# Non-local attention block: the third query block's exponentials and theta's last low part moved in the tick schedule

### What does this kernel compute?

```python
x_theta = conv1x1(x, w1, b1).reshape(B, -1, C_MID)      # 2304 x 128
x_phi   = conv1x1(x, w2, b2).reshape(B, C_MID, -1)      # 128 x 2304
x_g     = conv1x1(x, w3, b3).reshape(B, -1, C_MID)      # 2304 x 128
att = softmax(einsum('bnc,bcm->bnm', x_theta, x_phi), axis=-1)
y   = einsum('bnm,bmc->bnc', att, x_g).reshape(B, C_MID, H, W)
return x + conv1x1(y, w4, b4)
```

### Which lines change?

The third query block's exponentials go from ticks 12, 13 and 14 to 13, 14 and 15; those of the first two blocks stay at 3 to 5 and 6 to 8. The low part of theta's sixth chunk (GpSimd) goes from tick 12 of the fifth step to tick 3 of the sixth, behind that tick's `pt_lo`.

```diff
-    EXP_AT = {unit_tick[UNITS * (q + 1) - 1] + 1 + p: (q, p) for q in range(GROUP) for p in range(PARTS)}
+    EXP_FROM = (3, 6, 13)
+    EXP_AT = {EXP_FROM[q] + p: (q, p) for q in range(GROUP) for p in range(PARTS)}
+    assert all(EXP_FROM[q] > unit_tick[UNITS * (q + 1) - 1] for q in range(GROUP))
+    LATE_THETA = 3
...
-                        if t == at:
+                        if t == at and s != SPLIT_STEP:
                             rest_of_theta(n + 1, c)
+                    if s == SPLIT_STEP + 1 and t == LATE_THETA and not last:
+                        rest_of_theta(n + 1, STEPS - 1)
                     if s == SPLIT_STEP and not last:
                         for c in PHI_AT.get(t, ()):
                             rest_of_phi(n + 1, c)
```

### What does the profiler show before the change?

The page is one execution under the profiler, slowest core; times in us unless marked ns, Lnnn a source line. Parts: engine busy times, 40 slices in busy tenths (PEclk is TensorE's granted clock), DMA queues, the critical chain, the costliest instruction groups (busy, mean ns, idle before and its releaser), DMA issues.

```text
span 1324.6 us, 23234 instructions
## 1 busy us (share of the span) xinstructions
PE 1270.7 (96%) x7632; PEld 1233.8 (93%) x7632; DVE 1023.3 (77%) x2266; ACT 897.1 (68%) x2024; POOL 798.3 (60%) x616
## 2 busy tenths in 40 slices
PE   7799999999999999999999999999999999999996
PEld 7699999999999998999989999899999999988986
DVE  6777788778877787787878877787788877887882
ACT  4576676767666676677667766677667766666774
POOL 2267575666656666666656767567575675744444
PEclk9899999999999999999999999999999999999998
DMA  5557547664486445845557556656656565466453
GB/s 155 166 138 192 155 108 208 166 187 120 122 234 181 133 131 150 245 133 142 151 150 214 148 154 163 174 160 166 164 152 182 151 192 157 108 191 155 108 124 104
DMA packets 134679, 209.79 MB, mean 158 GB/s; under 512 B 22945, under 2 KB 79265, under 8 KB 134561
## 3 DMA queue, kind: packets, MB, share of 16 engines
q1 hardware_dynamic: 106976, 167.84, 47.3%
q10 hardware_dynamic: 27584, 40.46, 10.2%
HBM read 57.21 MB, written 37.75 MB: 72 GB/s over the span
## 4 chain that ended last, share of the span: by engine, by line
PE 70%; DVE 16%; POOL 7%; issue 2%; DMA 2%; ACT 1%; SPq 1%; ACTq 0%; DVEq 0%
PE ps_s L440 11%; PE ps_s L441 11%; PE ps_s L442 11%; PE ps_y L440 9%; PE ps_y L442 8%; PE ps_y L441 8%; DVE quads L805 7%; DVE prob L776 5%; PE ps_t L562 5%; PE ps_s L448 4%; POOL pt_lo L419 4%; POOL phi_lo L401 2%; DVE pt_lo L798 1%; DMA xc<-x 1%; PE ps_o L440 1%
## 5 line engine op out<-in xcount | busy, mean ns | idle before, releaser
L419 POOL TENSOR_TENSOR pt_lo<-prob,pt_hi 128x512 fp32r<-128x512 f32 x432 | 556.0, 1292 | 391.2 <-ACT pt_hi L715 390.8
L776 DVE TENSOR_SCALAR_CACHE_REDUCE prob<-ps_s 128x768 f32<-128x768 f32 x432 | 408.9, 948 | 121.1 <-PE ps_s L442 60.7
L639 ACT ACTIVATE prob<-prob,neg_max 128x768 f32<-128x768 f32 x432 | 401.7, 930 | 87.3 <-DVE neg_max L782 84.7
L440 PE MATMUL ps_y<-pt_hi,g 128*128 128x384 f32 x864 | 334.4, 387 | 25.9 <-POOL pt_lo L419 19.8
L715 ACT ACTIVATE pt_hi<-prob 128x512 fp32r<-128x512 f32 x432 | 271.3, 628 | 76.1 <-DMA prob<-quads 75.5
L711 ACT ACTIVATE pt_hi<-ps_t 128x256 fp32r<-128x256 f32 x432 | 164.3, 380 | 215.6 <-PE ps_t L562 207.5
L440 PE MATMUL ps_s<-phi_hi,th_hi 128*128 128x384 f32 x864 | 298.9, 346 | 6.2 <-DVE prob L776 4.9
L442 PE MATMUL ps_y<-pt_hi,g 128*128 128x384 f32 x864 | 295.8, 342 | 0.0
L441 PE MATMUL ps_y<-pt_lo,g 128*128 128x384 f32 x864 | 295.3, 342 | 0.0
L441 PE MATMUL ps_s<-phi_lo,th_hi 128*128 128x384 f32 x864 | 292.3, 338 | 0.0
L442 PE MATMUL ps_s<-phi_hi,th_lo 128*128 128x384 f32 x864 | 291.8, 338 | 0.0
(11 more groups left out here) (90 smaller groups left out, 1335.4 us busy)
## 6 DMA issues: line engine op xcount, KB each, us to landing
prob<-quads SPq DMA_DIRECT2D x384, 144.0 KB, 3.4
prob<-quads SPq DMA_DIRECT2D x480, 72.0 KB, 2.0
prob<-quads ACTq DMA_DIRECT2D x288, 72.0 KB, 3.4
xc<-x SPq DMA_DIRECT2D x48, 384.0 KB, 5.2
g_rows<-g_stage SPq DMA_DIRECT2D x48, 384.0 KB, 4.3
g<-g_rows SPq DMA_DIRECT2D x48, 384.0 KB, 5.8
res<-x SPq DMA_DIRECT2D x48, 384.0 KB, 4.3
out<-res ACTq DMA_DIRECT2D x47, 384.0 KB, 4.1
```

What stands on the lines that cost most here:

```text
L419: nc.gpsimd.tensor_tensor(ring_moved(pt_lo, k), moved_pair(s, k), ring_moved(pt_hi, k).bitcast(F32), ALU.subtract).then_inc(lo0_ready, 1)
L440: nc.tensor.matmul(dst, w_pair[0], x_pair[0], start=begin, stop=False)
L639: nc.scalar.activation(prob[:, s % 2, q, cols], prob[:, s % 2, q, cols], ACT.Exp, bias=neg_max[:, s % 2, q:q + 1], accum_out=part_sum[:, s ...
L776: nc.vector.tensor_scalar(prob[:, s % 2, q, part * 2 * UNIT:(part + 1) * 2 * UNIT].rearrange("p (u c) -> p u c", u=2), ps_s[:, at:at + 2, ...
```

### How fast was the old version?

| what | value |
|---|---|
| time, median of 3 runs | 1326.47 us (1325.11 to 1326.93) |
| the profiled execution: its time, and its span | 1326.49 us, 1324.6 us |
| TensorE matmul busy | 1270.7 us (96%) |
| VectorE busy | 1023.3 us (77%) |
| ScalarE busy | 897.1 us (68%) |
| GpSimd busy | 798.3 us (60%) |
| mean granted TensorE clock | 0.994 |
| exponentials (L639), 432 | 401.7 us busy, 930 ns each, idle before 87.3 us, of it 84.7 for the maximum (L782) |
| pt_lo on GpSimd (L419), 432 | 556.0 us busy, 1292 ns each, idle before 391.2 us |
| th_lo on GpSimd (L392), 48 | 49.1 us busy, 1023 ns each |
| weighing matmuls (L440, ps_y) | idle before 25.9 us, of it 19.8 for pt_lo (L419) |

### What did the forecast say?

TensorE was taken to bind, busy 1270.7 of 1324.6 us. 1.0 + 0.96, about 2.0 us per image, was cut to 1.4; 7 x 1.4 = 9.8 us off 1326.5 gave about 1317 us, range 1310 to 1325.

### Did it help?

The kernel now needs 0.54% less time.

| | before | after |
|---|---|---|
| median of the runs | 1325.31 us (6 runs, 1323.92 to 1326.93) | 1318.14 us (6 runs, 1316.44 to 1320.38) |
| ratio after to before, 95% interval | | 0.9946 (0.9933 to 0.9959) |
| profiled execution: time, span | 1326.49, 1324.6 us | 1317.96, 1316.1 us |

What follows compares the result with a forecast made beforehand.

Steps and rivals of the forecast that it cites:

- The exponentials: Sixth step, third block: exponentials a tick later let the rounding go ahead of ScalarE's 1.59 us wait; TensorE's 0.96 us vanishes.
- the other 40 steps: Steps outside the sixth ones with a successor, where ScalarE was said not to wait long.
- new waits for VectorE: Part of the 2.0 us per image turns into waits for VectorE, saturated there and already costing 0.6 us; 1.4 us left.
- Theta: Fifth to sixth step: low part leaves GpSimd's chain (1.07 us), so VectorE starts the score copies about 1.0 us sooner.
- The fear: Later exponentials delay the next step's first transpose, 0.15 us in each of 40 steps, ending near 1329 us; slower 0.08.
- 1.4 us per image: Gain taken for the fifth and sixth step of each of seven images, from about 2.0 us less new VectorE waits.

### Why was the prediction right in direction and range, and what it missed?

Forecast: 1317 us (1310 to 1325), 9.5 us below the 1326.5 of before. Measured: 1318.14 us against 1325.31, 7.2 us faster, ratio 0.9946 (0.9933 to 0.9959).

**The main cause of the gain is the exponentials' later tick.** With them alone the kernel was 4.9 us faster (ratio 0.9963, 0.9951 to 0.9975), with theta's part alone 2.2 us (0.9984, 0.9976 to 0.9993), with both 7.4 us in the same series (2.2 + 4.9 = 7.1). The parts act in different steps and add up. The later exponentials win because the rounding of the next pair no longer stands behind a wait for VectorE's maximum: TensorE's waits for `pt_lo` fell from 19.8 to 9.8 us.

**The exponentials, mechanism right.** The prediction said that ScalarE's first exponential of the third block, waiting 1.59 us for VectorE's maximum, holds the rounding of the next pair behind it, so that GpSimd and then TensorE wait, 0.96 us for TensorE. Moved behind that rounding, the exponential's wait fell to 0.53 us in the same place and TensorE's 0.96 us wait was gone; with theta's part alone both were unchanged, 1.59 and 0.96 us. ScalarE takes its instructions in order here: the rounding behind the waiting exponential started at 366.78 us, behind the exponential that began at 365.84; with the exponential a tick later the rounding went first, at 363.15 against 364.31 us. The Trainium skill, "TensorE: Matmul & The Clock Gate", section "Architectural detail: the array is 16× 32×32, not 1× 128×128", says of ScalarE and VectorE that their queues are strictly first in, first out; this trace agrees for ScalarE, by those starts and by the 3.06 us for which GpSimd sat behind that one 1.59 us wait.

**The exponentials, wrong places.** The prediction took ScalarE's wait for something of the sixth steps and spoke of the other 40 steps as ones "where ScalarE doesn't wait long". The trace of before has that wait in 46 steps: 1.58 to 1.60 us in 39 of them and 2.08 us in the seven fifth ones. What differs is TensorE. Its 0.9 to 1.0 us wait stood in all twelve steps that project nothing and still prepare a next step (seven sixth steps, five of the last image) and in none of the 35 with a projection (the fifth steps have another wait for `pt_lo`, 0.8 us each, which the change left as it was). In those 35 TensorE has the projections to work on meanwhile; the first step of the second image, before:

```profile
228.91 1.50 PE L448 MATMUL ps_s<-w,xc 128*128 128x128 f32 x12
...
230.54 0.94 ACT L639 ACTIVATE prob<-prob,neg_max 128x768 f32<-128x768 f32 x1 [1.59 <-DVE neg_max L782]
```

The prediction counted only the seven images with a successor; in the last image the change won 2.8 us (3.6 us with the exponentials alone). It took something off for new waits for VectorE, and these did not come: TensorE's two waits for VectorE were 7.2 and 4.9 us before, 7.2 and 4.6 us after. Instead the step after each sixth one gave back: TensorE's wait for ScalarE's copy of y went from 0.2 to 6.1 us in all, 5.2 of it in these seven steps, 0.63 us in the second image. ScalarE waits there 4.08 us for the last of the moved squares of probabilities, whose issues fill SyncE's queue from 357.5 to 370.6 us, and the copy stands behind. A TensorE that arrives 0.96 us sooner only waits longer for it. With g's first load behind those moves this wait fell from 4.5 to 0.8 us, which shows its source. It brought no time (ratio 0.9943 against 0.9951, intervals overlapping): GpSimd then waited 21.4 us for chunks of x, not 2.9, and TensorE 16.3 us for `pt_lo`, not 9.6.

**Theta, mis-sized: the step that failed.** The prediction said that VectorE would start the sixth step's score copies "about 1.0 us sooner", because theta's low part took 1.07 us of GpSimd's chain. The stretch across the fifth step became 0.33 us shorter in each of seven images, the same with and without the exponentials' part. In the second image, counted from the start of the same `pt_lo` subtraction of the fifth step, VectorE's first score copy of the sixth step came after 9.76 us in the kernel before (348.09 - 338.33) and after 9.41 us with the change (346.55 - 337.14): 0.35 us sooner, not 1.0. GpSimd met its next gates at once. GpSimd's subtractions of the fifth step and that copy, before:

```profile
338.33 1.31 POOL L419 TENSOR_TENSOR pt_lo<-prob,pt_hi 128x512 fp32r<-128x512 f32 x1
339.93 1.07 POOL L392 TENSOR_TENSOR th_lo<-th_sum,th_hi 128x384 fp32r<-128x384 f32 x1 [0.29 <-DVE th_hi L751]
340.96 1.15 POOL L401 TENSOR_TENSOR phi_lo<-phi,phi_hi 128x384 fp32r<-128x384 f32 x1
...
346.76 1.29 POOL L419 TENSOR_TENSOR pt_lo<-prob,pt_hi 128x512 fp32r<-128x512 f32 x1
...
348.09 0.96 DVE L776 TENSOR_SCALAR_CACHE_REDUCE prob<-ps_s 128x768 f32<-128x768 f32 x1 [2.15 <-POOL pt_lo L419]
```

And after:

```profile
337.14 1.29 POOL L422 TENSOR_TENSOR pt_lo<-prob,pt_hi 128x512 fp32r<-128x512 f32 x1
338.99 1.01 POOL L404 TENSOR_TENSOR phi_lo<-phi,phi_hi 128x384 fp32r<-128x384 f32 x1 [0.56 <-DVE phi_hi L770]
...
342.72 1.47 POOL L422 TENSOR_TENSOR pt_lo<-prob,pt_hi 128x512 fp32r<-128x512 f32 x1 [0.39 <-ACT pt_hi L720]
...
345.12 1.40 POOL L422 TENSOR_TENSOR pt_lo<-prob,pt_hi 128x512 fp32r<-128x512 f32 x1
...
346.55 0.96 DVE L781 TENSOR_SCALAR_CACHE_REDUCE prob<-ps_s 128x768 f32<-128x768 f32 x1 [1.18 <-POOL pt_lo L422]
```

It now waits 0.56 us for phi's high part, where it had waited 0.29 us for theta's, and 0.39 us for ScalarE's rounding, where before it was late and waited for neither. 1.03 us (start of theta's low part to start of the instruction behind) + 0.29 - 0.56 - 0.39 = 0.37 us should be left. From the start of the first of these subtractions to the step's last `pt_lo` done it was 9.72 us before (338.33 to 348.05) and 9.38 us after (337.14 to 346.52), 0.34 us less. At its new place theta's low part cost nothing: with it alone moved, the sixth stretches changed by 0.06 us in all.

**The fear that did not come true.** Exponentials a tick later could have held the next step's first transposes. In the steps of the images with a successor that are neither fifth, sixth nor the one behind it, the stretches changed by 0.05 us in all, and TensorE waited for an exponential once, 2.9 us, before and after. The sum for this fear was also off: 40 steps at 0.15 us make 6 us, not the 10 us that it was to eat, and with the forecast gain that ends near 1323 us, not 1329.

**The total was near for partly wrong reasons:** theta came out at a third of the 1.0 us and the new wait was not forecast, while the last image's gain was not counted either. In the places that the prediction counted (fifth, sixth and the step behind) the profiled execution won 2.27 + 2.41 + 0.20 = 4.9 us, half of the 9.8 us; the last image's 2.8 us brought the total nearer by luck. Of the 1.4 us per image that were forecast, the runs showed 0.33 us in the fifth stretch and, from the two executions of the change, 0.34 to 0.52 us in the sixth.

### What carries over to other kernels?

A wait in an in-order queue costs what stands behind it: put the instruction that waits for the slowest producer behind those that others already need. The length of an instruction on the chain of waits is only an upper bound of what taking it away brings; before sizing it, read how long after their other producers the instructions behind it start, since the second-latest producer takes over (here 1.07 us became 0.33 us). Look for the same stall in every stage of the kernel: a helper's wait costs time only where the binding engine has nothing to lay over it (here the wait stood in 46 steps and cost TensorE in twelve). Then look one stage on for a gate that does not move with it.

### What did the runs show of the hardware?

Where the DMA engines were nearly saturated, a load's place in the issue order moved the waiting from one engine to another and won no time. While the ten moves and the loads of g, x and the residual overlap, the core's DMA engines are busy 9 tenths or more in slice after slice (the kernel after, DMA share of 40 slices from 357 to 374 us):

```profile
DMA  0001562561625626989999999999999999999999
```

Issuing g's first 384 KB part after the moves, not before, let the squares land 0.9 us sooner. The load of x then took 7.1 to 7.9 us in five of six images, where it had taken 4.9 to 5.8 us; GpSimd waited 18.5 us more for it in all (21.4 - 2.9). The Trainium skill, "DMA: Bandwidth & Descriptors", section "Issuing engines are not separate DMA queues", says that DMAs from any issuing engine run on the same 16 engines and interleave; the busy share above agrees with it.
